# Bias strips in column parts, and fp32 for the unread matmuls around the attention loop

**Profiler page.** One profiled execution on the slowest core, in us unless ns is written; L12 is line 12 of the kernel. 1 busy time (PEld: TensorE's weight loads), 2 busy tenths in 40 slices (PEclk: granted clock), 3 DMA queues, 4 the chain that ended last, 5 costly groups with the idle time before them and its releaser, 6 DMA issues. The chain is left out here.

```text
span 627.0 us, 19833 instructions; the slowest of 8 cores (608.0 to 627.0 us)
## 1 busy us (share of the span) xinstructions
PE 580.5 (93%) x8252; PEld 358.4 (57%) x8252; DVE 481.8 (77%) x1456; ACT 384.9 (61%) x552; POOL 42.2 (7%) x133
## 2 busy tenths in 40 slices
PE   6979999889999999999999999999999898799676
PEld 2536466545656556576576565566555444588546
DVE  1867979778989989989899999999841434599241
ACT  3542757646767767767777777677785254488320
POOL 4200000000000000000000000000000041000000
PEclk9987779979999999999999999999999899799877
DMA  6686152533424425425234234222000413121000
GB/s 182 160 166 136 32 135 44 133 72 91 115 70 117 108 62 133 89 64 134 68 83 107 72 89 98 67 65 64 3 5 3 107 54 85 68 78 51 1 0 3
DMA packets 28870, 50.36 MB, mean 80 GB/s; under 512 B 13642, under 2 KB 20238, under 8 KB 26846
## 3 DMA queue, kind: packets, MB, share of 16 engines
q1 hardware_dynamic: 28126, 48.82, 31.3%
q10 hardware_dynamic: 656, 0.29, 0.4%
HBM read 41.78 MB, written 6.07 MB: 76 GB/s over the span
## 5 line engine op out<-in xcount | busy, mean ns | idle before, releaser
L846 DVE CUSTOM_DVE_ANT_0 p_bank<-p_bank,strip 121x484 f32<-121x484 f32 (+2 forms) x576 | 362.4, 690 | 34.1 <-DMA strip<-in_line 15.1
L719 ACT ACTIVATE work<-p_bank 121x968 f32<-121x968 f32 x192 | 187.7, 978 | 120.5 <-PE p_bank L512 100.1
L501 PE MATMUL p_bank<-queries,keys 111*32 111x484 bf16 (+4 forms) x2304 | 176.8, 372 | 2.2 <-issue 1.4
L529 PE MATMUL p_bank<-work,values 121*32 121x361 f32 (+1 forms) x1536 | 159.4, 470 | 0.8 <-ACT work L721 0.8
L478 PE MATMUL p_bank<-keys,queries 72*32 72x484 bf16 (+4 forms) x2100 | 150.9, 372 | 8.1 <-DVE tops L846 8.0
L478 PEld LDWEIGHTS p_bank<-keys,queries 72*32 72x32 bf16 (+2 forms) x2100 | 77.4, 97 | 80.2 <-DVE tops L846 25.4
L721 ACT ACTIVATE work<-p_bank 121x476 f32<-121x476 f32 x192 | 108.0, 562 | 0.0
L501 PEld LDWEIGHTS p_bank<-queries,keys 111*32 111x32 bf16 (+2 forms) x2304 | 73.0, 96 | 45.5 <-ACT work L719 16.5
L846 DVE DVE_READ_ACCUMULATOR2_ANT tops<- 121x1 f32 (+1 forms) x576 | 81.0, 141 | 0.0
L512 PE MATMUL p_bank<-band,turn_in 108*32 108x284 bf16 (+20 forms) x1088 | 76.0, 248 | 1.6 <-issue 1.6
L529 PEld LDWEIGHTS p_bank<-work,values 121*32 121x32 f32 (+1 forms) x1536 | 54.3, 111 | 15.3 <-issue 3.7
(11 more groups left out here) (250 smaller groups left out, 460.2 us busy)
## 6 DMA issues: line engine op xcount, KB each, us to landing
strip<-in_line SPq DMA_DIRECT2D x70, 216.8 KB
strip<-in_line SPq DMA_DIRECT2D x14, 227.6 KB
queries<-d_qp SPq DMA_DIRECT2D x15, 203.1 KB
keys<-d_kp SPq DMA_DIRECT2D x15, 203.1 KB
t_krows<-d_kc SPq DMA_DIRECT2D x14, 203.1 KB
strip<-in_line SPq DMA_DIRECT2D x2, 1311.6 KB
t_cbias<-in_cross_line SPq DMA_DIRECT2D x4, 564.1 KB
d_step<-step_rows SPq DMA_DIRECT2D x12, 135.4 KB
```

The lines of the kernel that those rows point to most:

```text
L501: far = nc.tensor.matmul(b_ps[SUB * i:SUB * i + height, c, 0:CW[c]], m.keys[j][0:ROWS, KT * t + SUB * i:KT * t + SUB * i + height], m.quer ...
L529: last = nc.tensor.matmul(o_ps[32 * q:32 * q + 32, 0:QC], m.values[j][0:rows, t, :], probs[0:rows, t % 2, QC * q:QC * q + QC], start=(t == ...
L719: nc.scalar.activation(out[:, 0:CH * LOW].rearrange("p (c x) -> p c x", c=LOW), b_ps[0:rows, 0:LOW, 0:CH], ACT.Exp).then_inc(low_exp, 1)
L846: nc.vector.tensor_tensor_reduce(out=block_ps, in0=block_ps, in1=m.strip[i][0:rows, x0:x0 + w], scale=1.0, scalar=-3e38, op0=ALU.add, op1= ...
```

**Starting point.**

| | before |
|---|---|
| time, median of 3 runs (lowest to highest) | 689.32 us (627.87 to 695.55) |
| the profiled execution | 628.81 us |
| its span, slowest core (core 3) | 627.0 us |
| spans of the 8 cores | 608.0 to 627.0 us |
| granted TensorE clock, means of the cores | 0.939 to 0.961 |
| TensorE busy | 580.5 us (93%) |
| VectorE busy | 481.8 us (77%) |
| ScalarE busy | 384.9 us (61%) |
| DMA, mean | 80 GB/s |

**Task.**

```python
rp = k - q
bucket = jnp.where(rp < 0, jnp.minimum(-rp, MD - 1), jnp.minimum(rp, MD - 1) + MD)
bias = emb[bucket].transpose(2, 0, 1)
...
scores = jnp.einsum('bhqd,bhkd->bhqk', q, k) / jnp.sqrt(hd)
scores = scores + bias[None]
attn = jax.nn.softmax(scores, axis=-1)
out = jnp.einsum('bhqk,bhkd->bhqd', attn, v)
```

**Modification.** A strip is no longer loaded in six parts of about 20 partitions, but in six parts of all 121 partitions and about 463 columns each, from the high columns to the low ones. The first two parts of the strip of head u+3 are issued after 12 and 24 blocks of head u+1, which had the same buffer; the other four after 0, 4, 8 and 12 blocks of head u+2. The four high parts and the two low parts have semaphores of their own; VectorE waits for the high ones ahead of block 0 and for the low ones ahead of block 12. The stores of two groups of step rows move from rounds 0 and 1 of SyncE's loop to rounds 3 and 6. The unread matmul behind each of the first 51 blocks is now fp32, 128 rows and 112 columns, instead of bf16, 72 rows and 484 columns; ahead of the loop there are 16 and 5 instead of 13 and 3 unread fp32 matmuls of 484 columns, and at its end 6 in fp32 with 128 rows instead of 25 in bf16 with 72.

```diff
-STRIP_PARTS, PACE = 6, 4
+STRIP_EDGE = (2775, 2312, 1849, 1386, 923, 460, 0)
+HIGH_PARTS, LOW_PARTS = 4, 2
+LOW_AT = 4 * NC
+FILL = 112
...
-def load_strip_part(eng, m, h, part):
-
-    p0, p1 = (KT * n // STRIP_PARTS for n in (part, part + 1))
-    src = bass.AP(m.inputs["line"].tensor, h * (KT * GLEN) + KT - 1 + p0 * (GLEN - 1), [[GLEN - 1, p1 - p0], [1, SW]])
-    eng.dma_start(m.strip[h % 2][p0:p1, :], src).then_inc(m.strip_in[h % 2], 16)
+def load_strip_columns(eng, m, h, part):
+
+    z, a = STRIP_EDGE[part], STRIP_EDGE[part + 1]
+    src = bass.AP(m.inputs["line"].tensor, h * (KT * GLEN) + KT - 1 + a, [[GLEN - 1, KT], [1, z - a]])
+    landed = m.strip_in[h % 2] if part < HIGH_PARTS else m.strip_low[h % 2]
+    eng.dma_start(m.strip[h % 2][:, a:z], src).then_inc(landed, 16)
...
-    return 16 + 16 * STRIP_PARTS * (h // 2)
+    return 16 + 16 * HIGH_PARTS * (h // 2)
...
-            for part in range(STRIP_PARTS):
-                load_strip_part(sp, m, 2, part)
+            for part in range(HIGH_PARTS + LOW_PARTS):
+                load_strip_columns(sp, m, 2, part)
...
-                if 1 <= u and u + 2 < H:
-                    for part in (4, 5):
-                        sp.wait_ge(maxed, NA * (u + 1) + PACE * (part + 1) + 2)
-                        load_strip_part(sp, m, u + 2, part)
+                if u + 3 < H:
+
+                    for part in range(2):
+                        sp.wait_ge(maxed, NA * (u + 1) + 12 * (part + 1))
+                        load_strip_columns(sp, m, u + 3, part)
                 if u + 1 < H:
                     place_shift(u + 1)
-                if u < 2:
-                    step_group_stores(sp, m, u + 2)
                 if u + 3 < H:
 
-                    for part in range(4):
-                        sp.wait_ge(maxed, NA * (u + 2) + PACE * part)
-                        load_strip_part(sp, m, u + 3, part)
+                    for part in range(2, HIGH_PARTS + LOW_PARTS):
+                        sp.wait_ge(maxed, NA * (u + 2) + 4 * (part - 2))
+                        load_strip_columns(sp, m, u + 3, part)
+                if u in (3, 6):
+                    step_group_stores(sp, m, u // 3 + 1)
...
-            for _ in range(13):
+            for _ in range(16):
                 nc.tensor.matmul(bank[:, 0, 0:CH], m.centre[:, :], x[:, 0:CH], start=True, stop=True)
             n1.tensor_var(pe, svar_ps)
-            for _ in range(3):
+            for _ in range(5):
                 nc.tensor.matmul(bank[:, 0, 0:CH], m.centre[:, :], x[:, 0:CH], start=True, stop=True)
...
-                    nc.tensor.matmul(bank[0:rows, filler_bank, 0:w], m.queries[j][0:NPROD, KT * t:KT * t + rows],
-                                     m.keys[j][0:NPROD, CH * c:CH * c + w], start=True, stop=True)
+                    nc.tensor.matmul(bank[:, filler_bank, 0:FILL], m.centre[:, :], x[:, 0:FILL], start=True, stop=True)
...
-            for _ in range(25):
-                nc.tensor.matmul(b_ps[0:KT, 0, 0:CH], m.queries[0][0:NPROD, 0:KT], m.keys[0][0:NPROD, 0:CH], start=True, stop=True)
+            for _ in range(6):
+                nc.tensor.matmul(b_ps[:, 0, 0:CH], m.centre[:, :], x[:, 0:CH], start=True, stop=True)
...
+                    if n == LOW_AT and u >= 2:
+                        dve.wait_ge(m.strip_low[i], 16 * LOW_PARTS * (u // 2))
```

More of the change, by code:

```diff
@@ L1531, in build @@
             m.strip_in = [sem(f"strip_in{i}") for i in range(2)]
+            m.strip_low = [sem(f"strip_low{i}") for i in range(2)]
             with nc.cleanup_on_exit():
```

**Predicted.** The prediction took VectorE to limit the loop, with TensorE close behind. From 628.8 us on core 3 it took 15 us for strip waits and 3 us for the clock, giving 611 us, range 600 to 625.

**Effect.** The kernel now needs 3.1% less time.

The change makes the kernel faster: the ratio to the kernel before is 0.9685 (95% interval 0.9622 to 0.9749). Its times are 605.0 to 607.11 us in four runs, median 606.04 us. Of the four runs of before, two (689.32 and 695.55 us) were slow ones, and the ratio leaves them out and compares with the other two, 623.59 and 627.87 us.

What follows compares the result with a forecast made beforehand.

Steps and rivals of the forecast that it cites:

- larger term, the strip waits: In the loop on core 3, VectorE should lose nearly all of its 15.1 us of waits for bias strips; 15 us counted.
- 3 us for the clock: Ahead of the loop and at its start, added matmuls keep TensorE's clock up, saving 3 of 7.4 us of score waits.
- earlier issue: Column parts that the first tile reads are issued about 21 us ahead; the last row parts came a few microseconds ahead.
- VectorE is the limit and does not win a wait back: In the loop VectorE is busy 24.79 of 25 us, TensorE close behind, so time lost in a wait stays lost.
- The 690 ns of an addition: In the loop, 576 bias additions of 690 ns each were said to fill nearly all of core 3's 404 us.
- the five added ahead of the loop: Five more unread matmuls of about 0.8 us fit into waits of 2.4 and 2.0 us and should keep the clock up.
- The strongest way to a slower kernel: Clock still falls at 41 us, fp32 matmuls cost 15 us over 51 blocks, more small descriptors: 642 us; slower given 0.12.
- Cores 0 and 4: Ending at 619.2 and 621.4 us before, they come to 609 and 610 us, so no core holds the time above 611.
- The matmuls at the loop's end: Unread matmuls at the end of the loop keep their length, so they change the time by 0 us.

**Why the prediction was right and where it was wrong.**

The forecast was 611 us, in a range of 600 to 625, from the profiled 628.8 us; 606.04 us came. Its direction was right, and so was the size of its larger term, the strip waits. Its smaller term, 3 us for the clock, is the step that failed: on the core that it was summed for the clock gave back 9.3 us. The reason that it gave for the larger term, earlier issue, was wrong too.

**The main cause.** The bias strips no longer hold VectorE up, and they are cut so that they disturb less: six parts of all 121 partitions and about 463 columns instead of six of 20 or 21 whole rows of 11.1 KB. With the strips of the change alone (new shape, new schedule and the moved step stores together, all unread matmuls as before) the ratio was 0.9806, and the mean loop of 393.6 us lost 12.2 us. The shape by itself shows in two kernels that issue all parts in the same early burst: with whole rows the ratio is 0.9999, with columns 0.9768, and the loop is 15.0 us shorter. The rest of the gain is the clock: the new unread matmuls took another 4.9 us off (381.4 to 376.5 us).

**VectorE is the limit and does not win a wait back.** Right. Waits for strips and scores lost 17.8 us in the mean of the cores and the loop 17.1 us. The 690 ns of an addition can't be summed as they were, since additions overlap what stands next to them: they cover 362.4 us of the 404 us on core 3, not 397.

**15 us for the strip waits of the slowest core.** Right in size: 15.1 us went to 0 there. The reason given was that the column parts are issued earlier. That step failed. With the matmuls of the change and column parts on the old, late schedule, 1.9 us of strip waits a core were left, where row parts left 11.1 us. The kernel with row parts has two groups of step stores in their old place as well, just ahead of strip parts, but behind 200 us, when these are long issued, it is 0.9 against 3.2 us. From the end of issue to the addition it took 3.0 to 3.7 us with columns there and 5.1 to 7.3 us with rows. And row parts issued early enough to leave no strip wait gave no gain (0.9999): TensorE got 9.2 us of waits a core that end with nothing the profile names, 8.2 us of them ended by a late block of its instructions. The same burst in column parts had 1.6 us of such waits and a ratio of 0.9768. The schedule of the change is worth 1.5 to 2.3 us of loop beside the shape.

**3 us for the clock.** Too small; this is the mis-sized term. The forecast looked only at the fall of the clock at 41 us and counted 3 of the 7.4 us of waits there. Of these, 4.0 us were one wait ahead of the first addition, which shrank to 3.0 us while the first addition moved from 41.3 to 42.8 us, so it gave nothing; the 3.5 us behind it went. The forecast left out the second fall, at 72 to 84 us, with 3.9 us of waits for scores in 72 to 90 us, and the third, behind the longest strip wait, with 1.9 us in 115 to 140 us. All of that went too, and the clock gave back 9.3 us where 3 stood in the sum. Another 2.0 us of waits for scores at full clock went beside them, and with the 15.1 us for the strip that is the whole 26.4 us by which the loop of core 3 is shorter (403.9 to 377.5 us). With a start 1.5 us later and 1.7 us more behind the loop its span went from 627.0 to 603.8 us. The forecast's 611 us is a device time; by the same 18 us the span would have been 609 us.

**Which matmuls keep the clock up.** The forecast credited the five added ahead of the loop and gave the fp32 matmuls behind the 51 blocks nothing. With the added ones alone (bf16 again in the blocks, column parts) the mean loop was 381.0 us, 0.4 us less than with neither, though 6.3 us less on core 3, whose clock had fallen at 42 us. The fp32 ones took off 4.5 us more.

**The strongest way to a slower kernel,** fp32 matmuls that take 0.3 us longer in each of 51 blocks, did not come. TensorE's timeline on core 3 after, at full clock, and the same before:

```profile
42.49 0.37 PE L478 MATMUL p_bank<-x,centre 128*128 128x112 f32 x2
42.70 0.37 PE L476 MATMUL p_bank<-keys,queries 72*121 72x484 bf16 x1
```
```profile
55.44 0.37 PE L473 MATMUL p_bank<-keys,queries 72*121 72x484 bf16 x1
55.65 0.98 PE L449 MATMUL p_bank<-x,w 128*128 128x484 f32 x2
```

From its start to the start of the next matmul the unread one holds TensorE for 0.21 us in either form. Nor did smaller pieces harm the queues, which that way to a slower kernel had added: on core 3, 36722 packets of the main queue instead of 28126 took 29.6% of the engines' time instead of 31.3%. The price of 642 us that it was given is 627 and 15 us, which leaves out the 15 us that the strips give back.

**Other cores.** Cores 0 and 4 were forecast at 609 and 610 us and came to 602.5 and 599.9 us (spans; by the sum, core 4 would be 609 too). On core 0 it is mostly the same term: its waits for scores went from 13.8 to 3.0 us. On core 4 they went from 10.7 to 4.4 us, and the time behind the last addition from 187.5 to 181.3 us, which no part of the forecast has and no run explains.

**The matmuls at the loop's end** were given 0 us, and the time from the last addition to the end went from 183.4 to 184.0 us in the mean; nothing more was tried on them.

**What to carry to other kernels.**

When a load is late, ask how it is cut before asking when it is issued: here parts of all partitions and few columns landed in about half the time of parts of few whole rows, and an earlier issue of the latter only moved the wait to TensorE. Sum the waits of the limiting engine over the whole stage, with the granted clock beside them, since a stall can cost its own length and then the clock behind it. When an engine stops where the program waits for nothing, look in the trace for the packets of its instruction queue. Of two changes that each meet the other's wait, one alone can look worthless (0.9964 here) and still be worth 4.9 us of loop once the other is in.

**What was not expected of the hardware.**

With bf16 unread matmuls of 72 rows in the blocks, TensorE's clock fell to the lower level at 65 us, with the engine busy for 20.90 of the 21 us up to 63 us and 1.74 of the next 2. With fp32 unread ones of 128 rows, which hold the engine as long, it stayed at 1.00, and not because the engine was busier: in 60 to 65 us it was busy for 4.59 of 5 us on one core that kept the clock, and for 4.64 of 5 on the core that then lost it. Whether the rows or the type do it stays open. The Trainium skill, "TensorE: Matmul & The Clock Gate", section "What's actually happening", has the gate follow how busy the engine has been; here it fell on a busy engine, and the measurement decides.

Strip transfers in rows of 11.1 KB, issued in a burst, went with stops of TensorE of up to 3.5 us in the midst of a group of matmuls that waits for no semaphore, 4.3 to 13.3 us of unshown waits a core; the same bytes in pieces of 1.85 KB went with 0 to 3.8 us. Most of these stops are late instruction blocks: in the mean of the cores 8.2 us with rows in a burst and 0.9 us with columns in a burst end 1.3 to 1.65 us after the end of a 16 KB packet of the instruction queue, and with columns spread over the head before it is 0.03 us. How the rows hold the block up on the DMA engines stays open.
